# A Mamba block and a mixture of eight experts: skip term turned instead of multiplied, fuller TensorE operands, and a new loop order

### Which function is being tuned?

```python
def reference(x, ...):                       # x is 8 x 512 x 128; one sequence per core
    x = x + layernorm(attn(layernorm(x)))    # attn: the Mamba block below
    x = x + layernorm(ffn(layernorm(x)))     # ffn: the experts below
    return x

def attn(x):                                 # layernorm with gain and bias first, + x at the end
    xi, z = split(xn @ W_in)                 # 2 x 256 channels
    xc = silu(conv4(xi) + conv_b)            # causal, 4 taps, per channel
    dt_lo, Bm, Cm = split(xc @ W_xp, [8, 24])
    delta = softplus(dt_lo @ W_dt + dt_bias) # W_dt is 8 x 256
    A = -exp(A_log)                          # 256 x 16
    h = h * exp(delta_t * A) + (delta_t * xc_t) * B_t    # per token, 16 states
    y = sum_n(h * C_t) + xc * D_skip         # the skip term
    return (y * silu(z)) @ W_out + x

def ffn(x):                                  # 8 experts, the two largest logits get a softmax weight
    w = softmax(top2(x @ W_router + b_router))
    return sum_e(w[:, e] * (relu(x @ W1[e] + b1[e]) @ W2[e] + b2[e]))    # 128 -> 512 -> 128
```

### What was edited?

- **Skip term.** Before, GpSimd made two diagonal matrices of D_skip, and TensorE multiplied xc by them. Now GpSimd scales xc by D_skip (block 0 ahead of the loop, blocks 1 to 3 at step 19), and TensorE transposes the scaled tile. The skip of block 0 is put at step 11 instead of 5.
- **W_dt.** It lies in a zeroed tile of 48 rows, and the matmul takes all 48 rows of xdc (step size, gap, C) instead of the first 8.
- **Output biases.** b2 and the turned weights lie in zeroed tiles of 128 rows, and the matmul takes 128 rows instead of 8.
- **Filler.** One matmul on zeros (128 columns) ahead of the first step sizes and one behind them; KEEP may now act from step 4 on.
- **Order.** All tables have new values. Of KEEP, the entries that act are those at steps where its function issues something: before 10: 2, 28: 1, 29: 2, 37: 3, 39: 1; now 23: 1, 27: 1, 29: 1, 37: 2, 38: 1. GpSimd makes none of the sums of two products in block 0 (two before). BEHIND, HIDDEN, LAYER2 and EXPERT, which are cut here, move pieces by some steps.

```diff
--- before.py
+++ after.py
@@ -16,34 +16,34 @@
 EXP_LN_TABLES, SILU_TABLES, SOFTPLUS_TABLES = "natural_log_exp_and_others", "silu_and_others", "softplus"
 
 
-KEEP = {5: 1,
- 6: 1,
- 7: 1,
- 10: 2,
- 16: 3,
- 17: 2,
- 18: 3,
- 19: 1,
- 20: 1,
- 28: 1,
- 29: 2,
- 37: 3,
- 39: 1,
- 40: 6,
+FILL = [1, 1]
+
+KEEP = {16: 1,
+ 17: 4,
+ 20: 2,
+ 22: 1,
+ 23: 1,
+ 27: 1,
+ 29: 1,
+ 37: 2,
+ 38: 1,
+ 40: 5,
  41: 4,
  42: 1,
- 43: 6,
- 44: 2,
- 45: 3,
- 46: 6,
- 47: 4,
- 50: 3,
- 51: 1,
+ 43: 5,
+ 45: 5,
+ 46: 5,
+ 47: 6,
+ 48: 1,
+ 49: 4,
+ 51: 3,
  52: 4,
- 53: 1,
- 54: 1,
- 57: 2,
- 59: 6}
+ 53: 3,
+ 54: 6,
+ 55: 1,
+ 56: 6,
+ 57: 1,
+ 58: 4}
 
 
...
-PREPARE = {'pe_conv0': 0,
- 'pe_conv1': 9,
- 'pe_conv2': 10,
- 'pe_conv3': 12,
- 'pe_gate0': 4,
- 'act_silu': 4,
+PREPARE = {'pe_conv0': 3,
+ 'pe_conv1': 10,
+ 'pe_conv2': 11,
+ 'pe_conv3': 14,
+ 'pe_gate0': 5,
+ 'act_silu': 19,
  'pe_gate1': 16,
  'pe_xdbl': 16,
- 'dve_xdbl': 25,
- 'pe_dt': 21,
- 'act_soft': 10}
-LEAD = {0: 7, 1: 3, 2: 2, 3: 1}
-DECAY = {1: 10, 2: 58, 3: 93}
-TURN_B1 = {'pe': 28, 'act': 32}
-STEP_INPUT = {1: 24, 2: 35, 3: 36}
-POOL_ADDS = {0: [1, 1, 0, 0, 0, 0, 0, 0],
+ 'dve_xdbl': 22,
+ 'pe_dt': 23,
+ 'act_soft': 28,
+ 'pool_skip': 19}
+LEAD = {0: 4, 1: 3, 2: 3, 3: 2}
+DECAY = {1: 31, 2: 62, 3: 94}
+TURN_B1 = {'pe': 29, 'act': 41}
+STEP_INPUT = {1: 27, 2: 36, 3: 47}
+POOL_ADDS = {0: [0, 0, 0, 0, 0, 0, 0, 0],
  1: [0, 1, 0, 1, 0, 0, 1, 1],
  2: [1, 1, 0, 1, 0, 1, 1, 0],
  3: [1, 1, 0, 0, 1, 0, 0, 0]}
 
...
+LAYER1 = {0: [8, 15, 15, 16, 20, 26, 34, 43],
...
+OUTPUT = {0: 53, 1: 63, 2: 79, 3: 70}
...
@@ -236,15 +237,14 @@
         wconv = sb("wconv", [P, TAPS, DI])
         wxp_raw = sb("wxp_raw", [P, NH, RANK + 2 * NST])
         wxp = sb("wxp", [P, NH, XR])
-        wdt = sb("wdt", [RANK, DI])
+        wdt = sb("wdt", [C_ROW + NST, DI])
         wout = sb("wout", [P, NH, D])
         wrt = sb("wrt", [P, E])
         w1 = sb("w1", [P, E, DF])
         w2 = sb("w2", [P, E, FC, D])
-        b2s = sb("b2s", [E, D])
+        b2s = sb("b2s", [P, D])
         brb = sb("brb", [P, E])
         ident = sb("ident", [P, P])
-        diag = sb("diag", [P, NH, P])
         pick0 = sb("pick0", [XR, NST])
         pick = sb("pick", [XR, NST], F32R)
         ones = sb("ones", [P, E])
@@ -257,6 +257,7 @@
         xnT = sb("xnT", [P, PAD + T])
         conv0 = sb("conv0", [P, NH, P])
         xc = sb("xc", [P, NH, T])
+        xcd = sb("xcd", [P, NH, T])
         gz = sb("gz", [P, NCH, DI])
         xd = sb("xd", [XR, T], F32R)
         xdc = sb("xdc", [C_ROW + NST, T])
@@ -286,7 +287,7 @@
         tied, order, above = sb("tied", [P, NCH, E]), sb("order", [P, NCH, E]), sb("above", [P, NCH, E])
         room, ex = sb("room", [P, NCH]), sb("ex", [P, NCH, E])
         sm, wr = sb("sm", [P, NCH]), sb("wr", [P, NCH, E])
-        wrT = sb("wrT", [E, T])
+        wrT = sb("wrT", [P, T])
         hb = sb("hb", [P, HID, FC, P])
         acc = sb("acc", [P, NCH, D])
         xo = sb("xo", [P, NCH, D])
@@ -317,7 +318,9 @@
         b1_rows_loaded, b1_turned, b1_copied = sem("b1_rows_loaded"), sem("b1_turned"), sem("b1_copied")
         pick_made, a_exp, a_made, w_folded, wxp_made = (sem("pick_made"), sem("a_exp"), sem("a_made"),
                                                         sem("w_folded"), sem("wxp_made"))
-        diag_made, pad_zeroed, idle_zeroed, ones_made = (sem("diag_made"), sem("pad_zeroed"), sem("idle_zeroed"), sem("ones_made"))
+        skip_scaled, pad_zeroed, idle_zeroed, ones_made = (sem("skip_scaled"), sem("pad_zeroed"), sem("idle_zeroed"), sem("ones_made"))
+        bias_zeroed, route_zeroed = sem("bias_zeroed"), sem("route_zeroed")
+        step_zeroed = sem("step_zeroed")
 
         norm, rs_ready, xn_ready, xh_ready = sem("norm"), sem("rs_ready"), sem("xn_ready"), sem("xh_ready")
         xnT_filled, xnT_ready, u_filled, z_filled = sem("xnT_filled"), sem("xnT_ready"), sem("u_filled"), sem("z_filled")
@@ -388,7 +391,8 @@
             sp.dma_start(late_rows[DTB:DTB + NH, :], dt_bias.rearrange("(h p) -> h p", p=P)).then_inc(late_loaded, 16)
             sp.dma_start(late_rows[DSC:DSC + NH, :], D_skip.rearrange("(h p) -> h p", p=P)).then_inc(late_loaded, 16)
             sp.dma_start(wxp_raw[:, :, :], W_xp.rearrange("(h p) n -> p h n", p=P)).then_inc(wxp_loaded, 16)
-            sp.dma_start(wdt[:, :], W_dt).then_inc(wdt_loaded, 16)
+            sp.wait_ge(step_zeroed, 1)
+            sp.dma_start(wdt[DT_ROW:DT_ROW + RANK, :], W_dt).then_inc(wdt_loaded, 16)
             sp.dma_start(conv_raw[:, :], conv_w.rearrange("c a k -> (c a k)").partition_broadcast(P)).then_inc(conv_loaded, 16)
             sp.dma_start(wz[:, :], W_in[:, DI:2 * DI]).then_inc(wz_loaded, 16)
             sp.dma_start(b1_rows[:, :], b1.rearrange("e (f p) -> (e f) p", p=P)).then_inc(b1_rows_loaded, 16)
@@ -420,7 +424,8 @@
             sp.dma_start(wout[:, :, :], W_out.rearrange("(h p) n -> p h n", p=P)).then_inc(ffn_loaded, 16)
             sp.dma_start(wrt[:, :], W_router).then_inc(ffn_loaded, 16)
             sp.dma_start(brb[:, :], b_router.partition_broadcast(P)).then_inc(ffn_loaded, 16)
-            sp.dma_start(b2s[:, :], b2).then_inc(ffn_loaded, 16)
+            sp.wait_ge(bias_zeroed, 1)
+            sp.dma_start(b2s[0:E, :], b2).then_inc(ffn_loaded, 16)
             load_w1(0)
             store_c(1)
             load_c(1)
@@ -472,11 +477,14 @@
                 pool.tensor_scalar(xh[:, c, :], xs[:, c, :], mv[:, c, 0:1], rs[:, 0, c:c + 1], ALU.subtract, ALU.mult
                                    ).then_inc(xh_ready, 1)
 
-            def skip_weights():
-                pool.wait_ge(late_copied, 1)
+            def skip_input(g):
+                if g == 0:
+                    pool.wait_ge(late_copied, 1)
+                pool.wait_ge(xc_ready, NH * (g + 1))
                 for h in range(NH):
-                    last = pool.tensor_scalar(diag[:, h, :], ident[:, :], late_cols[:, DSC + h:DSC + h + 1], None, ALU.mult)
-                last.then_inc(diag_made, 1)
+                    last = pool.tensor_scalar(xcd[:, h, group(g)], xc[:, h, group(g)], late_cols[:, DSC + h:DSC + h + 1], None,
+                                              ALU.mult)
+                last.then_inc(skip_scaled, 1)
 
             def step_input(c):
                 pool.wait_ge(delta_ready, NH)
@@ -540,6 +548,8 @@
                 for k in range(1, NCH):
                     if STEPS * c + s == STEP_INPUT[k]:
                         step_input(k)
+                if c == 0 and s == PREPARE["pool_skip"]:
+                    skip_input(1)
                 for k, at in ((c - 2, s + STEPS), (c - 1, s)):
                     if k >= 0:
                         for name, stage_of in (("pool_top", top_two), ("pool_mask", mask), ("pool_weights", weights),
@@ -547,7 +557,7 @@
                             if at == BEHIND[k][name]:
                                 stage_of(k)
 
-            skip_weights()
+            skip_input(0)
             for c in range(NCH):
                 for p in range(NP):
                     for q in range(4):
@@ -665,7 +675,9 @@
 
             def turn_weights(c):
                 act.wait_ge(wrT_filled, c + 1)
-                act.activation(wrT[:, span(c)], work[0:E, 0:P], ACT.Copy).then_inc(wrT_ready, 1)
+                if c == 0:
+                    act.wait_ge(route_zeroed, 1)
+                act.activation(wrT[0:E, span(c)], work[0:E, 0:P], ACT.Copy).then_inc(wrT_ready, 1)
 
             def begin_sum(c):
                 act.wait_ge(b2_filled, c + 1)
@@ -795,6 +807,11 @@
                     last = pe.matmul(bank[:, i * DI:(i + 1) * DI], xnT[:, t], wz[:, :], start=True, stop=True)
                 last.then_inc(z_filled, 1)
 
+            def fill(k):
+                pe.wait_ge(idle_zeroed, 1)
+                for _ in range(FILL[k]):
+                    pe.matmul(hpsum[0][:, 0:P], idle[:, 0:P], idle[:, 0:P], start=True, stop=True)
+
             def x_dbl(g):
                 n = P if g == 0 else REST
                 if g == 0:
@@ -811,7 +828,7 @@
                 pe.wait_ge(xdc_ready, 1)
                 pe.wait_ge(cols_copied, 1)
                 for h in range(NH):
-                    last = pe.matmul(opsum[:, h * P:(h + 1) * P], wdt[:, h * P:(h + 1) * P], xdc[DT_ROW:DT_ROW + RANK, span(0)],
+                    last = pe.matmul(opsum[:, h * P:(h + 1) * P], wdt[:, h * P:(h + 1) * P], xdc[:, span(0)],
                                      start=True, stop=True)
                 last.then_inc(first_dt, 1)
 
@@ -823,7 +840,7 @@
                     else:
                         pe.wait_ge(gz_ready, 1)
                     last = pe.matmul((hpsum[1] if h == 0 else opsum)[:, 0:REST], wdt[:, h * P:(h + 1) * P],
-                                     xdc[DT_ROW:DT_ROW + RANK, P:T], start=True, stop=True)
+                                     xdc[:, P:T], start=True, stop=True)
                 last.then_inc(dt_filled, 1)
 
             def spread_b(c, p):
@@ -843,14 +860,15 @@
 
```

(120 more changed lines are left out.)

### What does the profiler show before the change?

The page is one execution under the profiler, slowest core; times in us unless marked ns, Lnnn a source line. Parts: engine busy times, 40 slices in busy tenths (PEclk is TensorE's granted clock), DMA queues, the critical chain, the costliest instruction groups (busy, mean ns, idle before and its releaser), DMA issues.

```text
span 132.7 us, 2645 instructions; the slowest of 8 cores (129.7 to 132.7 us)
## 1 busy us (share of the span) xinstructions
PE 115.3 (87%) x817; PEld 100.3 (76%) x817; DVE 91.3 (69%) x238; ACT 98.5 (74%) x337; POOL 76.0 (57%) x124
## 2 busy tenths in 40 slices
PE   0517989999896989999999999899999899999980
PEld 0306747575565579999989899899999789999970
DVE  2294578276878869998789999969989524242252
ACT  3367799957897489997869999838999427709831
POOL 4027706976295967999708999972898600530000
PEclk9999999999999999999999999999999999999999
DMA  2650288400498979104500000000000000000001
GB/s 70 114 159 0 58 231 213 179 0 10 82 249 238 328 246 382 64 5 123 193 5 2 2 0 20 0 0 5 0 0 5 20 0 2 0 7 0 0 0 40
DMA packets 6397, 10.12 MB, mean 76 GB/s; under 512 B 1528, under 2 KB 3184, under 8 KB 6384
## 3 DMA queue, kind: packets, MB, share of 16 engines
q1 hardware_dynamic: 5964, 9.83, 25.2%
q10 hardware_dynamic: 420, 0.14, 0.4%
HBM read 9.67 MB, written 0.29 MB: 75 GB/s over the span
## 4 chain that ended last, share of the span: by engine, by line
PE 62%; DVE 14%; issue 8%; ACT 6%; POOL 4%; DMA 4%; SPq 1%; DVEq 0%; POOLq 0%
PE opsum L943 15%; PE hpsum L927 13%; PE ypsum L864 7%; DMA xs<-in_L_attn_x 4%; PE work L747 3%; PE hpsum L778 3%; PE vb L840 3%; PE ypsum L943 3%; PE vb L927 3%; DVE vb L1080 2%; DVE hst L1094 2%; PE work L806 2%; DVE stc L1013 2%; PE work L889 1%; PE opsum L795 1%
## 5 line engine op out<-in xcount | busy, mean ns | idle before, releaser
L531 POOL TENSOR_TENSOR pring<-hst,cb 128x512 f32<-128x512 f32 x32 | 40.8, 1276 | 10.3 <-DMA cb<-c_dram 6.7
L633 ACT ACTIVATE aring<-delta,Amat 128x127 f32<-128x127 f32 x128 | 41.0, 396 | 0.0
L1094 DVE TENSOR_TENSOR_SCAN hst<-aring,vb 128x512 f32<-128x512 f32 x32 | 38.8, 1213 | 1.1 <-ACT aring L633 1.1
L681 ACT ACTIVATE hb<-hpsum,b_cols 128x128 f32<-128x128 f32 x112 | 31.6, 380 | 1.4 <-PE hpsum L927 1.0
L927 PE MATMUL hpsum<-xft,w 128*128 128x128 f32 x224 | 30.3, 280 | 0.0
L943 PE MATMUL opsum<-w,hb 128*128 128x128 f32 x224 | 30.1, 278 | 0.1
L943 PEld LDWEIGHTS opsum<-w,hb 128*128 128x128 f32 x224 | 27.2, 192 | 0.4 <-issue 0.2
L927 PEld LDWEIGHTS hpsum<-xft,w 128*128 128x128 f32 x224 | 27.1, 192 | 0.4
L1080 DVE TENSOR_TENSOR vb<-du,vb 128x512 f32<-128x512 f32 x32 | 21.9, 688 | 4.2 <-PE vb L840 3.7
L1153 DVE SCALAR_TENSOR_TENSOR acc<-opsum,wr,acc 128x128 f32<-128x128 f32 x28 | 9.7, 345 | 10.7 <-PE opsum L943 6.8
L864 PE MATMUL ypsum<-ident,pring 128*128 128x128 f32 x100 | 15.8, 276 | 0.0
(11 more groups left out here) (139 smaller groups left out, 147.9 us busy)
## 6 DMA issues: line engine op xcount, KB each, us to landing
cb<-c_dram SPq DMA_DIRECT2D x8, 512.0 KB, 6.2
w<-in_L_ffn_W SPq DMA_DIRECT2D x2, 1024.0 KB, 9.9
conv_raw<-in_L_attn_conv_w SPq DMA_DIRECT2D x1, 512.0 KB, 5.0
out_x<-xo SPq DMA_DIRECT2D x4, 64.0 KB, 1.5
xs<-in_L_attn_x SPq DMA_DIRECT2D x1, 192.0 KB, 4.8
win<-in_L_attn_W_in ACTq DMA_DIRECT2D x1, 128.0 KB, 2.7
wz<-in_L_attn_W_in SPq DMA_DIRECT2D x1, 128.0 KB, 4.9
wout<-in_L_attn_W_out SPq DMA_DIRECT2D x1, 128.0 KB
```

The lines of the kernel that those rows point to most:

```text
L531: pool.tensor_tensor(pring[:, i % RP, :, :, :], hst[:, 2 * p:2 * p + 2, :, :], cb[:, c % CBUF, 2 * p:2 * p + 2, :].unsqueeze(2).broadcast_ ...
L633: act.activation(aring[:, i % RA, s, h, 1:P], delta[:, h, c * P + 1:(c + 1) * P], ACT.Exp, scale=Amat[:, h, n:n + 1]).then_inc(exp_done, 1)
L681: last = act.activation(hb[:, i % HID, f, :], hidden_bank(c, e)[:, f * P:(f + 1) * P], ACT.Relu, bias=b1_cols[:, u:u + 1])
L1094: dve.tensor_tensor_scan(hst[:, 2 * p:2 * p + 2, :, :].rearrange("p s h t -> p (s h t)"), aring[:, i % RA, :, :, :].rearrange("p s h t -> ...
```

### How fast was the old version?

| | |
|---|---|
| time, median of 3 runs | 134.57 us (134.56 to 134.59) |
| profiled execution's own time | 134.7 us |
| span of its slowest core | 132.7 us (cores: 129.7 to 132.7) |
| TensorE matmul, busy | 115.3 us, 87% of the span |
| TensorE weight load, busy | 100.3 us, 76% |
| ScalarE, busy | 98.5 us, 74% |
| VectorE, busy | 91.3 us, 69% |
| GpSimd, busy | 76.0 us, 57% |
| chain of waits by engine | TensorE 62%, VectorE 14%, issue 8%, ScalarE 6%, GpSimd 4%, DMA 4% |

### What did the forecast say?

TensorE was taken to bound the kernel from 48 us on, so gains had to come earlier: 134.6 - 1.6 - 0.4 - 0.4 = 132.2, with 0.2 given back, predicted 132.4 us, range 130.9 to 134.2.

### Did it help?

The edit saved 0.78% of the run time.

| | before | after |
|---|---|---|
| time, median of 20 runs | 134.70 us (134.15 to 135.43) | 133.84 us (132.66 to 134.71, and one of 146.57) |
| ratio after to before | | 0.9922, 95% interval 0.9899 to 0.9945 |
| profiled execution's own time | 134.7 us | 134.03 us |
| spans of its eight cores | 129.7 to 132.7 us | 130.2 to 132.2 us |
| TensorE matmul, busy (slowest core) | 115.3 us | 112.4 us |

What follows compares the result with a forecast made beforehand.

Steps and rivals of the forecast that it cites:

- What bounds the kernel: From 48 us to the end TensorE bounds the kernel, its work nearly unchanged; a gain must come from starting this part earlier.
- The convolution's end, 1.6 us: Last convolution quarter in the head: the second SiLU, at 28.78 after waiting 1.61 us for TensorE, can start 1.6 us earlier.
- the means named: In the head: filler behind x_dbl, a convolution moved to fill the gap, and two idle matmul pairs (1.88 us) removed.
- The third means named: In the head: a convolution moved to fill the gap should, with the filler, bring TensorE's fast rate forward from near 22.7.
- the gaps that the forecast read at 18.0 and 18.5 us: TensorE gaps in the head, with one at 12.3, after which the fast rate comes only near 22.7.
- The further 0.8 us: Gate and x_dbl closed up, some 0.4 us; idle matmuls dropped before the second block's start and cheaper skips, about 0.4.
- GpSimd's new work, feared at up to 4 us: Scaling xc for blocks 1 to 3, between block 0's products 3 and 4, ahead of block 1's du: up to 4 us.
- the 0.2 us given back for all that follows the head: Allowance of 0.2 us against the gain for what follows, taken off after the sum of 132.2.
- The head: Gains ahead of TensorE's bound part: 1.6 us at the second SiLU, then 0.4 and 0.4 us more.

### Why the gain came, and why it was half of the one forecast

**Main cause.** The time is that of the slowest of eight cores, and what makes a core slow is where its TensorE runs at half rate. Before, five of eight cores came late through the head: their first gate product took 2.0 us instead of 1.08, and they reached layer 1 some 36.2 to 37.1 us after their first x_dbl matmul, the other three after 34.6 to 34.9. After the change all eight take 34.7 to 35.1 us. That is worth 1.2 to 2.4 us on a late core. Against it the change opened a break of 1.51 us or more on TensorE just ahead of layer 1 of block 0 on seven of eight cores (at most 0.47 us before), and behind it the granted clock fell to 0.5 (1.2 GHz) on two of them; these took 86.3 us from layer 1 to the end instead of 84.9 to 85.0. With one more matmul on zeros in that break no core fell there, no core span of 32 reached 131.5 us (30 of 136 in the kernel after, 108 of 208 before), and the kernel took 132.93 us, ratio 0.9889 against 0.9922; the two intervals still touch, so it is the spans and not the times that carry this. The break alone is not enough: most cores that had it did not fall.

**What bounds the kernel** (TensorE from 48 us on, so the gain must come from the head): right. From layer 1 to the end the undisturbed cores take 84.7 to 84.9 us before and 84.9 to 85.0 after. The skip term as transposes, the wider bias product and the new order of the experts gained nothing there that shows.

**The convolution's end, 1.6 us:** right on a late core. The second SiLU waited 1.61 us for TensorE before and does not wait now; du for block 1 starts at 33.00 instead of 34.64 us, and layer 1 at 45.94 instead of 47.78. From the first x_dbl matmul to the second gate product the late cores took 17.6 to 18.2 us before, the others 16.0, and after the change all eight take 16.0 to 16.1. Two of the means named do this, and each alone does most of it. With only the two matmuls on zeros inside the convolution removed it is 16.0 to 16.5 us, though TensorE still ran at half rate, and two such cores finished at 129.9 us. With only the two fillers added it is 16.0 to 16.7 us, and seven of eight cores have a faster first gate product. The third means named, the convolution quarter moved to another step, moved nothing: no other piece of TensorE's work lies between the two steps. (Of the gaps that the forecast read at 18.0 and 18.5 us, the trace has one, of 0.52 us.)

**The further 0.8 us** (gate and x_dbl closing up, fewer matmuls on zeros, cheaper skips): too large. Layer 1 came 1.84 us earlier in all, so 0.2 us were left of this. Apart from the two inside the convolution the change drops one matmul on zeros ahead of layer 1, and that one had stood in the wait that is now the break.

**GpSimd's new work, feared at up to 4 us:** mis-sized and without effect. It took 2.47 us, ended at 30.3 us, and du then waited for ScalarE's delta, as before.

**The step that failed** was the 0.2 us given back for all that follows the head. On the slowest core it was 1.4 us: from layer 1 to the end it took 86.3 us, where the slowest core before took 84.9. The head was mis-sized too, 1.84 us instead of 2.4. With both as measured the sum comes out: a span of 132.7 - 1.84 + 1.4 = 132.3 us, and 132.2 was measured. Behind the 0.2 stood one core taken for all eight. Where no clock falls, the spans after are 130.2 to 130.8 us, which with the 1.8 us between span and time gives 132.6 at most, and three of the 17 runs, in which no core reached 131.5 us, took 132.66 to 133.16. In the other 14 at least one core did, with a mean clock of 0.982 to 0.987, and the slowest core sets the time.

**How much each part gives.** Without the two fillers the kernel after has a ratio of 0.9953, so they bring about 0.3%, with intervals that overlap. With the step-size matmuls back over 8 rows it has 0.9914, no difference. The rest is not divided further; that it goes with the matmuls on zeros, placed anew, is likely from the traces and not shown by a time. The parts do not add up. In the kernel before, the fillers alone made it slower (1.0048), and the removal of the two matmuls on zeros alone did not make it faster (135.35 against 134.42 us, two runs), since each time some cores fell to half rate at 33 us, with three matmuls on zeros in a row under the fall. In the kernel after these three stand apart, and its profile has no fall there. With the fillers and W_dt over 48 rows together the falls at 33 us were gone and the ratio was 0.996.

**Left open:** why the kernel before never falls (no mean clock under 0.99 in 208 core spans), though its step-size matmuls have 8 rows and its breaks are like those of its variants. Part of it may be when each core reaches full rate. With the fillers added to the kernel before, the four cores that fell had a first gate product of 1.50 to 1.99 us, a range in which the kernel before has no core. But with the two matmuls on zeros removed, four of six cores with a product of 2.0 us fell, and none of the five before. What the 48 rows do in the kernel before, and what the 128 rows of the bias product do at all, is open too.

### To carry to other kernels

Where the metric is the slowest core, read the head and the body of every core and not of the one on the page: a spread of 3 us between cores that run the same program is a state that a change can turn, and the forecast is made on the worst core of after. Matmuls on zeros are part of the schedule: one taken out, or a wait that grows behind them, can halve TensorE's rate later, and several in a row become the delay themselves when the clock falls under them. Count how often each state comes over all core spans; one profile with eight cores is too few.

### What did the runs show of the hardware?

- The granted clock of the records was 1.00 in the head of the kernel before while the same product took 2.0 us there and 1.08 us later; the half rate at the start shows only in the durations. The Trainium skill, "TensorE: Matmul & The Clock Gate", Part 1, says that the slow clock is the default and that activity releases it. The durations agree with that (2.0 against 1.08 us), the clock record does not show it.
- The same program reached full rate at different points on different cores: by 18.1 us on cores 3, 5 and 7 of the kernel before, near 22 to 23.5 us on the others (an estimate from eight records of the convolution that start at 21.2 to 22.0 us and take 3.13 to 3.76 us instead of 2.79). The Trainium skill, the same section, says that this point varies from run to run. These traces agree, and show it from core to core.
- In the profiled executions a stretch read 0.50 or 1.00, and in between only where a switch lay in it. The Trainium skill, the same section, says that the gate has two states, 1.2 and 2.4 GHz; these traces agree.
- When a core reached full rate went with where it fell later: in three profiles with the same order of work up to that point the seven of 24 cores with a first gate product of 1.34 to 1.58 us are the seven whose clock fell at 40 us.
- A break on TensorE of 1.5 us was followed by a fall on some cores and not on others: two of seven in the kernel after, none of five in the same kernel with 8 rows, two of five without the fillers.
- In the kernel before with two fillers, step-size matmuls over 8 rows went with falls (23 of 56 core spans with a mean clock under 0.99); with 48 rows, 40 of them on zero weights, and the same columns, there were 6 of 80. In the kernel after the same exchange showed no such effect: 7 of 24 over 8 rows, 63 of 136 over 48. So it is not shown that the rows do it.
